# The residual's load of each group issued by ScalarE instead of SyncE

### What does this kernel compute?

```python
def attn(ctx, q_in, mask, ...):          # 16 heads of depth 16
    q = heads(layernorm(x) @ Wq + bq); k = heads(ctx @ Wk + bk); v = heads(ctx @ Wv + bv)
    logits = where(mask, q @ k.T / sqrt(16), -inf)
    return merge(softmax(logits) @ v) @ Wo + bo
def ffn(n):                              # _bitlinear: ternary weights times a scale
    h = bitlinear(n, w_fc) + gate * (n @ v.T @ fast_b.T @ u.T)
    return bitlinear(relu(h) ** 2, w_proj)
x = x + tanh(g_xattn) * attn(ctx, x)     # this x is the residual that the changed load brings in
x = x + tanh(g_ffn) * ffn(layernorm(x))
```

### Which lines change?

The function that issues the residual's load moves, unaltered, from SyncE's walk to ScalarE's. It stays at slot 7: on ScalarE that lies after the copy into kept (slot 5) and the first of the two evictions into nt_hi (Turn3, slot 6), and ahead of the second (slot 7). It still waits for the copy to be finished (x1_kept), and in the first group for w_split.

```diff
@@ block.sync
-            def load(g):
-                need(sp, x1_kept, g)
-                if isinstance(g, int) and g == 0:
-                    sp.wait_ge(w_split, 2)
-                sp.dma_start(x1[:, :, :], x[bass.ds(SG * g, SG)].rearrange("b p d -> p b d")).then_inc(res_loaded, 16)
...
-            walk(sp, {"XLoad": x_load, "Load": load, "ShiftTurn": shift, "XLow": x_proj, "XStack": x_stack, "Store": store})
+            walk(sp, {"XLoad": x_load, "ShiftTurn": shift, "XLow": x_proj, "XStack": x_stack, "Store": store})
@@ block.scalar
+            def load(g):
+                need(act, x1_kept, g)
+                if isinstance(g, int) and g == 0:
+                    act.wait_ge(w_split, 2)
+                act.dma_start(x1[:, :, :], x[bass.ds(SG * g, SG)].rearrange("b p d -> p b d")).then_inc(res_loaded, 16)
...
-            walk(act, {"Weights": weights, ...
+            walk(act, {"Load": load, "Weights": weights, ...
```

More of the change, by code:

```diff
@@ L824, in up @@
                 act.activation(sq_hi[:, u, :], relu[:, u % 2, :], ACT.Square).then_inc(sq_hi_made, 1)
-            walk(act, {"Weights": weights, "Absolute": absolute, "Signs": signs, "XTurn": x_turn, "XCtx": x_ctx,
+            def load(g):
[3 more added lines that the diff above has]
+                act.dma_start(x1[:, :, :], x[bass.ds(SG * g, SG)].rearrange("b p d -> p b d")).then_inc(res_loaded, 16)
+            walk(act, {"Load": load, "Weights": weights, "Absolute": absolute, "Signs": signs, "XTurn": x_turn, "XCtx": x_ctx,
                        "XProj": x_proj, "XMid": x_mid, "ShiftTurn": shift, "Exp": exp_scores, "Turn2": turn2,
```

### What did one profiled run look like?

One profiled execution on the slowest core, in us unless ns is written; L12 is line 12 of the kernel. 1 busy time (PEld: TensorE's weight loads), 2 busy tenths in 40 slices (PEclk: granted clock), 3 DMA queues, 4 the chain that ended last, 5 costly groups with the idle time before them and its releaser, 6 DMA issues.

```text
span 602.8 us, 11490 instructions
## 1 busy us (share of the span) xinstructions
PE 483.8 (80%) x3900; PEld 363.3 (60%) x3900; DVE 398.1 (66%) x796; ACT 256.9 (43%) x432; POOL 261.0 (43%) x247
## 2 busy tenths in 40 slices
PE   0681687779996899789996999689968997599595
PEld 0371565566685567656774677466856676467475
DVE  6268657788766776857767776786677757465542
ACT  1441134236622583148523762367316831284260
POOL 7344145327910583137603781169114831053143
PEclk9995577879997799969996999789986999599888
DMA  7429927982599429951897169933991199400101
GB/s 243 159 95 129 158 95 116 95 136 86 97 96 110 134 75 112 108 166 54 107 99 166 60 110 98 132 105 94 100 122 65 57 124 99 88 6 2 36 0 36
DMA packets 85900, 59.79 MB, mean 99 GB/s; under 512 B 5584, under 2 KB 83440, under 8 KB 85872
## 3 DMA queue, kind: packets, MB, share of 16 engines
q1 hardware_dynamic: 85872, 59.43, 59.5%
HBM read 42.23 MB, written 17.18 MB: 99 GB/s over the span
## 4 chain that ended last, share of the span: by engine, by line
PE 27%; issue 20%; DMA 15%; POOL 13%; DVE 12%; SPq 11%; ACT 3%; POOLq 0%; DVEq 0%; ACTq 0%
DMA out_x<-kept 11%; SPq L475 10%; POOL square L1102 6%; PE bank_x L519 4%; PE bank_mix L640 4%; DMA k_stack<-scratch_qk 4%; PE bank_f L717 3%; PE bank_f L718 3%; POOL rest L1075 3%; POOL parts L1079 3%; PE bank_score L625 3%; PE bank_t L519 2%; DVE sq_lo L1024 2%; PE bank_f L519 2%; PE bank_t L651 2%
## 5 line engine op out<-in xcount | busy, mean ns | idle before, releaser
L787 ACT ACTIVATE probs<-bank_score 128x512 f32<-128x512 f32 x128 | 74.7, 592 | 76.7 <-PE bank_score L625 76.3
L948 DVE TENSOR_REDUCE maxima<-bank_score 128x4 f32<-128x512 f32 x128 | 86.5, 684 | 31.2 <-PE bank_score L597 29.6
L1102 POOL TENSOR_TENSOR square<-relu 128x512 f32<-128x512 f32 x64 | 72.7, 1139 | 40.3 <-ACT relu L821 38.2
L597 PE MATMUL bank_score<-k_stack,q_stack 97*128 97x128 bf16 x512 | 58.4, 251 | 34.0 <-DMA k_stack<-scratch_qk 21.7
L1024 DVE TENSOR_TENSOR sq_lo<-square,sq_hi 128x512 fp32r<-128x512 f32 x64 | 66.1, 1037 | 24.1 <-POOL square L1102 23.4
L717 PE MATMUL bank_f<-pj_tern,sq_hi 128*128 128x256 f32 x256 | 68.7, 300 | 4.4 <-DVE sq_lo L1024 4.1
L597 PEld LDWEIGHTS bank_score<-k_stack,q_stack 97*128 97x128 bf16 x512 | 37.5, 113 | 56.3 <-issue 32.8
L1107 POOL TENSOR_TENSOR kept<-y,kept 128x256 f32<-128x256 f32 x32 | 23.4, 731 | 101.3 <-DVE y L1032 101.2
L1075 POOL TENSOR_TENSOR rest<-qk,parts 128x512 f32<-128x512 f32 x32 | 44.4, 1388 | 46.2 <-DVE parts L933 46.2
L718 PE MATMUL bank_f<-pj_tern,sq_lo 128*128 128x256 f32 x256 | 64.3, 283 | 0.0
L640 PE MATMUL bank_mix<-probs,vals 128*32 128x128 f32 x1024 | 53.8, 288 | 1.9 <-DVE mix_t L971 1.9
(11 more groups left out here) (131 smaller groups left out, 955.8 us busy)
## 6 DMA issues: line engine op xcount, KB each, us to landing
scratch_qk<-parts SPq DMA_DIRECT2D x32, 384.0 KB, 2.5
q_stack<-scratch_qk SPq DMA_DIRECT2D x96, 128.0 KB, 5.3
k_stack<-scratch_qk SPq DMA_DIRECT2D x96, 128.0 KB, 9.3
x_in<-in_x SPq DMA_DIRECT2D x8, 512.0 KB, 4.2
c_in<-in_ctx_t SPq DMA_DIRECT2D x8, 512.0 KB, 3.6
x_and_norm<-in_x SPq DMA_DIRECT2D x8, 512.0 KB, 3.4
out_x<-kept SPq DMA_DIRECT2D x8, 512.0 KB, 10.8
fc_in<-in_w_fc_t SPq DMA_DIRECT2D x1, 1024.0 KB, 7.9
```

The source lines that it names most:

```text
L597: mm = pe.matmul(bank_score[:, s % 2, n * SEQ:(n + 1) * SEQ], q_stack[0:ROWS_S1, h, toks], k_stack[0:ROWS_S1, h, toks], start=True, stop=True)
L787: act.activation(probs[:, s % PROB_BUFFERS, :, :].rearrange("p n t -> p (n t)"), bank_score[:, s % 2, :], ACT.Exp, scale=float(DEPTH) ** - ...
L948: dve.tensor_reduce(maxima[:, b, 4 * quarter:4 * quarter + 4], bank_score[:, s % 2, :].rearrange("p (n k) -> p n k", n=4), AX_X, ALU.max). ...
L1102: pool.tensor_tensor(square[:, u % 2, :], relu[:, u % 2, :], relu[:, u % 2, :], ALU.mult).then_inc(square_made, 1)
```

### How fast was the old version?

| what | before |
|---|---|
| time, median of 3 runs | 601.08 us |
| span of the profiled execution | 602.8 us |
| TensorE matmul busy | 483.8 us (80%) |
| VectorE busy | 398.1 us (66%) |
| ScalarE busy | 256.9 us (43%) |
| GpSimd busy | 261.0 us (43%) |
| transfers: one hardware queue, 59.43 MB | 59.5% of 16 engines' span |
| residual's load: issues, size, median to landing | 8, 512 KB, 3.4 us |
| x_in's load: the same | 8, 512 KB, 4.2 us |
| store of kept: the same | 8, 512 KB, 10.8 us |
| stack loads of Q, of K: size, median to landing | 128 KB, 5.3 and 9.3 us |
| ScalarE idle before the copy into kept, for the store | 44.5 us, 6 times |
| SyncE's queue held at the residual's load, for that copy | 76.5 us, 7 times |

### What happened to the run time?

New time over old: 1.009, so slower.

The change made the kernel slower: 605.1 us (median of 9 runs, 602.88 to 608.02) against 600.78 us (9 runs, 596.17 to 602.9), a ratio of 1.009 with a 95% interval of 1.006 to 1.012. The changed kernel was measured once more beside the experiments: 606.36 us against 601.36 us, 1.0088 (1.0053 to 1.0123).

A forecast was written before the change was run, and what follows sets the result against it. The kernel was taken to be bound by a ring of waits through the output's store and ScalarE's copy into kept. Zero gained and zero to 0.3 us lost per group gave 601.5 us, range 598.5 to 606.

The forecast's parts named there:

- No change: Whole kernel: time stays the same, 601.5 us expected, range 598.5 to 606; chance 0.68.
- what feeds the ring: Repeated period: waits through the output's store (10.82 us per group) and ScalarE's copy into kept; residual's load hangs off it.
- the wait taken off SyncE: SyncE's wait for the copy, 76.5 us in seven waits, goes; only x_in's load moves up; zero gained.
- the price of the issue: On ScalarE between first and second nt_hi: one issue of 0.40 us, pushing the second back 0.2 to 0.4 us.
- Cost on the path: about zero: Delay of the second nt_hi is covered, since VectorE starts the second nt_lo only at 261.41; about zero cost.
- up to 0.3 us per group: Sum over a group of the repeated period: zero gained, zero to 0.3 us lost.
- The rival of the forecast: x_in's early load shares transfer engines with the store, landing some 2 us later in six groups: 613 us; slower 0.20.

### Why was the prediction wrong?

- **The outcome.** No change was the likeliest case, at 601.5 us with a range of 598.5 to 606. The time, 605.1 us, lies in the range, but the kernel is 0.9% slower (0.6 to 1.2%), clear of the noise. Slower had 2 chances in 10, and for another reason, which did not come.
- **Right: what feeds the ring, and the wait taken off SyncE.** The prediction saw a ring of waits from group to group that runs through the output's store. The store's landing, ahead of ScalarE's copy into kept, still sets when a group goes on. SyncE's long wait for the copy was worth nothing: only the load of x_in (x two groups ahead) moved up, from 1.93 us after the copy began to 6.83 us before it, and nothing waited for it.
- **Right: the price of the issue.** It was to take 0.40 us of ScalarE between the two evictions into nt_hi and took 0.38 us there, and VectorE's second step into nt_lo started as late after the copy as before (2.78 us in both).
- **Wrong: "Cost on the path: about zero".** This is the step that failed. The delay of ScalarE was followed to nt_lo, where 0.75 us of slack cover it (its input was ready at 260.66 and it started at 261.41 before the change), and not to the next instruction in ScalarE's order, the copy of the context into ct_hi. That one came 0.3 us later, and so did ct_lo, GpSimd's 2.37 us subtraction from it. VectorE's split of the row maxima, four short steps of which max_parts is the first, cannot finish while ct_lo runs. The split and what follows it on VectorE release GpSimd's next step on the chain (rest), which started 7.42 us after the copy into kept instead of 7.13, in four of the loop's five groups alike. The prediction had left up to 0.3 us per group open and counted it at zero; that the delay came to 0.29 us is luck, since it came by a path that the prediction did not have.
- **The main cause.** The kernel is slower because the issue stands ahead of the copy into ct_hi. With the issue moved behind that copy, and all else as the change left it, the kernel took 601.95 us beside 601.63 of the kernel before: the loss is gone. With the copy into ct_hi and ct_lo moved into the wait for the store, the kernel took 595.4 us with the change and 594.56 us without it, against 601.36: then the issue on ScalarE costs nothing that can be measured, and the move is worth 1% to either. That the issue ahead of ct_hi is needed for the loss is shown; that it is enough is not (see "Open").
- **Missed in the prediction: rows that were there.** The trace of before already had max_parts at 2.08 us for 32 elements per partition in four of the loop's groups, ending within 0.02 us of ct_lo, and at 0.17 us in the last period, which has no ct_lo. Twelve times its own shortest time was a wait inside its busy time.
- **The Trainium skill has the rule.** "SBUF — State Buffer", section "SBUF: two separate sides", says that VectorE and GpSimd share a pair of ports as "an exclusive lock, not a bandwidth split", and that whichever comes second, a GpSimd instruction or a VectorE one that needs the shared pair, waits for the whole instruction of the other. The traces agree where GpSimd came first: with ct_lo (2.37 us) already running, max_parts took 2.37 us; with ct_lo 0.02 us behind it, max_parts took 0.17 us and the next step 2.24 us. They do not show GpSimd waiting: that ct_lo, begun inside max_parts, took 2.38 us.
- **The size is open for the most part.** The 0.29 us in four groups and 0.05 us in the next come to 1.2 us of the 4.3 to 5.0 us between the medians. The remainder may lie in TensorE's clock. Before the change TensorE was busy for 0.52 us in the 3 us from 252 us on, with the store under way, and from 255 to 259 us its granted clock was 0.50 (1.2 GHz). The stage from rest to the transfer of the second half's row maxima took 18.4 us at a mean clock of 0.87 and 16.8 us at 1.00, and over all timed runs the mean clock was 0.885 before and 0.879 with the change. But the kernel before has such long stages too, and among runs of one kernel a clock lower by 0.006 goes with some 0.6 to 1.1 us only (an estimate from the timed runs). That the delay keeps the clock down is argued and not shown.
- **The rival of the forecast did not come.** The load of x_in, sent while the store had not landed, was to hold up the store and cost up to 12 us. The store landed after 10.7 us instead of 10.8, and with x_in early but the issue behind ct_hi the ratio was 0.9988 (0.9961 to 1.0014).
- **Open.** With the issue where the change put it, but x_in held back as before, the kernel took 602.37 us, a ratio of 1.0000 (0.9974 to 1.0026) instead of 1.009. So with one issue the loss needs the early x_in too. A small part is seen: the issue took 0.06 us more, ct_lo came just behind max_parts, and the chain lost 0.14 us less per group. With two issues of half the load in place of one, holding x_in gave 1.0059 (1.0022 to 1.0095) against 1.0102 (1.0069 to 1.0136), which overlap. The early x_in adds to the cost of the issue by a way that no trace here shows; alone it costs nothing that can be measured.

### What carries over to other kernels?

When an instruction is put into an engine's order, follow the delay to every later instruction of that engine until an idle gap takes it up, not only to the one that the chain of waits names: the same issue, with the load of x_in sent early, cost 0.9% ahead of the copy into ct_hi and nothing that could be measured behind it. Compare the longest with the shortest time of one and the same instruction as well: max_parts at 2.08 us beside 0.17 us was a wait hidden in busy time. Moving the GpSimd instruction away from it, together with the copy that feeds it, was worth 1% (over 6 us), about what the change of the issuing engine cost.

### What did the runs show of the hardware?

- A VectorE instruction on tiles in SBUF that came up while GpSimd's 2.37 us subtraction ran was held to its end: a tensor_scalar (0.17 us alone, 2.37 us), a scalar_tensor_tensor (0.19, 2.24) and a cast (0.18, 2.35). A few hundredths of a microsecond in who starts first decided which of them it was.
- An issue on ScalarE delayed the next activation by about 0.3 us, less than the 0.38 us of the issue itself: it overlapped the end of the activation in front (activation from 259.61 to 260.19, issue from 259.86).
- Where ScalarE's and SyncE's issues overlapped (259.86 and 259.97, with x_in held back), ScalarE's took 0.44 us instead of 0.38.
- The load of x_in, issued while the stacks and the store were under way in its queue, took 7.0 us to land instead of 4.2 and left the store's landing as it was (10.7 us, was 10.8).
